# Sums of squares in two parts for the norm product of a pipelined attention kernel

### Which function is being tuned?

```
q, k, v = split(x @ Wqkv)                # 16 heads of 64, float32
l2norm(t) = t / max(norm(t), 1e-12)      # over the 64 of a head
q, k = l2norm(q) * q_scale, l2norm(k) * k_scale
q, k = rotary(q), rotary(k)
out = softmax(mask(8 * q @ k.T)) @ v     # windows of 32, each sees the one before
```

### What was edited?

The sum of squares is copied by ScalarE into a rounded high part (type F32R), and GpSimd subtracts it to get a low part. The norm product becomes two matmuls of F32R operands that add into the same bank. On TensorE it moves from the end of the unit to behind the scores of the next one. To make room for the new tiles, the gated product of the feed-forward overwrites its input tile (`hh` becomes `gg`, with the waits that go with it), and some tiles of other stages change places; that part is cut here.

```diff
+        blocks_r = sbuf("blocks_r", 128, F32R)
+        sq_hi = sbuf("sq_hi", 2 * T, F32R)
+        sq_lo = sbuf("sq_lo", 2 * T, F32R)
...
             def norms(i):
-                need(pe, p["sqadd"], i + 1)
+                need(pe, p["sq_lo_pool"], i + 1)
                 need(pe, p["scale_dve"], i)
-                pe.matmul(bank[2][:, :], blocks_s[:, :], sqs[:, i % 2, :], start=True, stop=True).then_inc(p["n2_mm"], 1)
+                pe.matmul(bank[2][:, :], blocks_r[:, :], sq_hi[:, i % 2 * T:i % 2 * T + T], start=True, stop=False)
+                pe.matmul(bank[2][:, :], blocks_r[:, :], sq_lo[:, i % 2 * T:i % 2 * T + T], start=False, stop=True) \
+                    .then_inc(p["n2_mm"], 1)
...
                 if 0 <= un < NU:
                     scores(un)
+                if 0 <= i - 1 < 2 * NG:
+                    norms(i - 1)
                 if 0 <= i < 2 * NG:
                     project(i)
...
                     attend(un - 1)
-                if 0 <= i < 2 * NG:
-                    norms(i)
...
+            def square_high(i):
+                need(act, p["sqadd"], i + 1)
+                need(act, p["n2_mm"], i - 1)
+                act.activation(sq_hi[:, i % 2 * T:i % 2 * T + T], sqs[:, i % 2, :], ACT.Copy).then_inc(p["sq_hi_act"], 1)
...
                     turned_out(un - 1)
+                if 0 <= i < 2 * NG:
+                    square_high(i)
+                if 0 <= un - 1 < NU:
                     heads_out(un - 1)
...
             def square_sum(i):
                 need(pool, p["sq_act"], i + 1)
-                need(pool, p["n2_mm"], i - 1)
+                need(pool, p["sq_lo_pool"], i - 1)
                 pool.tensor_tensor(sqs[:, i % 2, :], sqb[:, i % 2, 0, :], sqb[:, i % 2, 1, :], ALU.add).then_inc(p["sqadd"], 1)
+
+            def square_low(i):
+                need(pool, p["sq_hi_act"], i + 1)
                 need(pool, p["n2_mm"], i - 1)
+                at_ = slice(i % 2 * T, i % 2 * T + T)
+                pool.tensor_tensor(sq_lo[:, at_], sqs[:, i % 2, :], sq_hi[:, at_].bitcast(F32), ALU.subtract) \
+                    .then_inc(p["sq_lo_pool"], 1)
...
                     normalise(un)
                 if 0 <= i < 2 * NG:
                     rotate(i)
+                    square_low(i)
                 next_weights(n, u)
```

More of the change, by code:

```diff
@@ L103, in program @@
         xraw = sbuf("xraw", T)
-        ARENA = 38300
+        ARENA = 36136
         arena = sbuf("arena", ARENA)
@@ L157, in program @@
         gg = take(3 * T).rearrange("p (j t) -> p j t", j=3)
-        hh = take(3 * T).rearrange("p (j t) -> p j t", j=3)
         at[0] = phase_at
@@ L166, in program @@
         h2b = take(B * (T + 1)).rearrange("p (b t) -> p b t", b=B)
-        traw = take(4 * C)
         tmix = take(2 * 8 * C).rearrange("p (x c) -> p x c", x=2)
@@ L172, in program @@
         wfull = take(T)
-        rwx = take(NTOK).rearrange("p (b t) -> p b t", b=B)
+        rwflat = take(NTOK)
+        rwx = rwflat.rearrange("p (b t) -> p b t", b=B)
+        maskf = rwflat[:, 0:2 * 512]
         m_runs = [take(T + 1) for _ in range(2)]
@@ L182, in program @@
         bvs = [take(T) for _ in range(2)]
-        kkb = take(4 * T).rearrange("p (x t) -> p x t", x=4)
+        kkflat = take(4 * T)
+        kkb = kkflat.rearrange("p (x t) -> p x t", x=4)
+        traw = kkflat[:, 0:4 * C]
         rrs = [take(T) for _ in range(2)]
-        maskf = take(2 * 512)
         at[0] = phase_at
@@ L216, in program @@
         ew2_s = take(E * H2).rearrange("p (e f) -> p e f", e=E)
+        ht = take(2 * 2 * T).rearrange("p (s h t) -> p s h t", s=2, h=2)
         assert at[0] <= phase_at
@@ L221, in program @@
         otok = take(NTOK).rearrange("p (m c) -> p m c", c=C)
-        ht = take(2 * 2 * T).rearrange("p (s h t) -> p s h t", s=2, h=2)
         sel = wq_hi[:, 0:DK * 128].rearrange("p (i h r) -> p i h r", i=DK, h=NH)
@@ L240, in program @@
                   "max_dve sub_dve sum_dve rec_dve rot_dve scale_dve resid_dve fxc_dve fmul_dve xh_dve hh_dve fres_dve "
-                  "split_hi split sqadd rotadd norm_pool xs_lo_pool")
+                  "split_hi split sqadd sq_hi_act sq_lo_pool rotadd norm_pool xs_lo_pool")
         wqkv_in, wo_in, w1_in, w2_in, lp_in = sem("wqkv_in"), sem("wo_in"), sem("w1_in"), sem("w2_in"), sem("lp_in")
@@ L574, in down @@
                 for j, (f0, fn) in enumerate(FT):
-                    mm = pe.matmul(bank[7][:, :], w2_s[0:fn, j, :], hh[0:fn, j, :], start=(j == 0), stop=(j == 2))
+                    mm = pe.matmul(bank[7][:, :], w2_s[0:fn, j, :], gg[0:fn, j, :], start=(j == 0), stop=(j == 2))
                 mm.then_inc(p["fy_mm"], 1)
@@ L873, in gelu @@
                     need(act, p["fg_mm"], 3 * m + j + 1)
-                    need(act, p["hh_dve"], 3 * m)
+                    need(act, p["fy_mm"], m)
                     act.activation(gg[0:fn, j, :], bank[(7, 3, 4)[j]][0:fn, :], ACT.Gelu,
@@ L1049, in _ @@
             dve.tensor_copy(identb[:, :], ident_s[:, :])
+            dve.tensor_copy(blocks_r[:, :], blocks_s[:, :])
             dve.tensor_copy(maskb[:, :], maskf)
@@ L1273, in gated @@
                 need(dve, p["fa_mm"], 3 * m + j + 1)
-                need(dve, p["fy_mm"], m)
-                dve.scalar_tensor_tensor(hh[0:fn, j, :], bank[(7, 3, 7)[j]][0:fn, :],
+                dve.scalar_tensor_tensor(gg[0:fn, j, :], bank[(7, 3, 7)[j]][0:fn, :],
                                          lp[0:fn, m // B, L_B1A + j:L_B1A + j + 1], gg[0:fn, j, :],
@@ L1434, in square_sum @@
                 need(pool, p["sq_act"], i + 1)
+                need(pool, p["sq_lo_pool"], i - 1)
+                pool.tensor_tensor(sqs[:, i % 2, :], sqb[:, i % 2, 0, :], sqb[:, i % 2, 1, :], ALU.add).then_inc(p["sqadd"], 1)
+            def square_low(i):
+                need(pool, p["sq_hi_act"], i + 1)
                 need(pool, p["n2_mm"], i - 1)
-                pool.tensor_tensor(sqs[:, i % 2, :], sqb[:, i % 2, 0, :], sqb[:, i % 2, 1, :], ALU.add).then_inc(p["sqadd"], 1)
+                at_ = slice(i % 2 * T, i % 2 * T + T)
+                pool.tensor_tensor(sq_lo[:, at_], sqs[:, i % 2, :], sq_hi[:, at_].bitcast(F32), ALU.subtract) \
+                    .then_inc(p["sq_lo_pool"], 1)
             def rotate(i):
```

### What did one profiled run look like?

The page is one execution under the profiler, slowest core; times in us unless marked ns, Lnnn a source line. Parts: engine busy times, 40 slices in busy tenths (PEclk is TensorE's granted clock), DMA queues, the critical chain, the costliest instruction groups (busy, mean ns, idle before and its releaser), DMA issues.

```text
span 2174.6 us, 59059 instructions
## 1 busy us (share of the span) xinstructions
PE 1912.4 (88%) x23984; PEld 1231.2 (57%) x24176; DVE 1636.6 (75%) x2426; ACT 1318.4 (61%) x2295; POOL 1180.0 (54%) x1044
## 2 busy tenths in 40 slices
PE   5327799999999999999998999999999999878997
PEld 2103566666666666666665666656666666525775
DVE  4686777778778777878777877777777877547997
ACT  3133666776676666666676666766667666545443
POOL 3001666576555765557755677555675655302764
PEclk8658999999999999999999999999999999989999
DMA  3000454334544444434444443444434443210000
GB/s 119 0 0 10 106 140 100 96 94 106 132 99 98 99 114 133 99 92 103 104 118 106 104 103 97 107 129 99 99 91 108 104 100 94 65 50 1 1 1 20
DMA packets 110937, 187.11 MB, mean 86 GB/s; under 512 B 25679, under 2 KB 43725, under 8 KB 109773
## 3 DMA queue, kind: packets, MB, share of 16 engines
q1 hardware_dynamic: 110668, 183.32, 33.6%
HBM read 21.76 MB, written 1.05 MB: 10 GB/s over the span
## 4 chain that ended last, share of the span: by engine, by line
PE 56%; ACT 18%; DVE 13%; issue 6%; DMA 4%; SPq 2%; POOL 1%; another core or an unknown queue 0%; DVEq 0%; ACTq 0%; POOLq 0%
PE bank L523 9%; PE bank L534 8%; PE bank L467 6%; PE bank L494 6%; PE bank L442 4%; ACT arena L851 4%; DMA arena<-xres 3%; DVE arena L1219 3%; PE bank L444 3%; PE bank L443 3%; ACT arena L845 2%; PE bank L702 2%; PE bank L692 2%; ACT arena L826 2%; ACT arena L827 2%
## 5 line engine op out<-in xcount | busy, mean ns | idle before, releaser
L1219 DVE SCALAR_TENSOR_TENSOR arena<-bank,arena 128x512 f32<-128x512 f32 x768 | 516.0, 735 | 1.4 <-ACT arena L827 1.0
L1436 POOL TENSOR_TENSOR arena<-arena 128x512 f32<-128x512 f32 x192 | 244.0, 1271 | 454.1 <-ACT arena L827 454.1
L1446 POOL TENSOR_TENSOR arena<-arena 128x512 f32<-128x512 f32 x192 | 246.8, 1286 | 284.9 <-DVE arena L1219 284.9
L857 ACT ACTIVATE arena<-bank 128x512 f32<-128x512 f32 x192 | 114.7, 597 | 352.1 <-PE bank L523 352.1
L1233 DVE TENSOR_REDUCE arena<-bank 128x8 f32<-128x512 f32 x192 | 132.3, 689 | 244.2 <-remote 244.2
L523 PEld LDWEIGHTS bank<-arena 128*64 128x64 f32 x6144 | 198.3, 140 | 200.9 <-ACT arena L851 121.1
L523 PE MATMUL bank<-arena 128*64 128x64 f32 x6144 | 225.0, 227 | 52.5 <-ACT arena L851 52.5
L494 PEld LDWEIGHTS bank<-arena 128*32 128x32 f32 x12288 | 180.3, 110 | 147.4 <-issue 146.5
L1447 POOL TENSOR_TENSOR arena<-arena 128x512 f32<-128x512 f32 x192 | 257.4, 1340 | 0.0
L1227 DVE SCALAR_TENSOR_TENSOR arena<-bank,arena 128x1024 f32<-128x1024 f32 x192 | 233.8, 1218 | 16.8 <-POOL arena L1447 12.5
L1451 POOL TENSOR_TENSOR arena<-arena 128x512 f32<-128x512 f32 x192 | 200.5, 1044 | 63.8 <-DVE arena L1243 63.8
(11 more groups left out here) (242 smaller groups left out, 3674.0 us busy)
## 6 DMA issues: line engine op xcount, KB each, us to landing
arena<-arena SPq DMA_DIRECT2D x384, 128.0 KB, 2.3
arena<-arena SPq DMA_DIRECT2D x768, 64.0 KB, 2.0
arena<-arena SPq DMA_DIRECT2D x96, 384.0 KB, 3.4
arena<-in_wqkv SPq DMA_DIRECT2D x6, 1536.0 KB, 8.4
arena<-arena SPq DMA_DIRECT2D x96, 96.0 KB, 3.6
arena<-in_wo SPq DMA_DIRECT2D x6, 512.0 KB, 5.4
xraw<-xres SPq DMA_DIRECT2D x24, 128.0 KB, 3.2
arena<-xres SPq DMA_DIRECT2D x24, 128.0 KB, 3.2
```

The costliest lines, as they stand in the source:

```text
L1219: ins = dve.scalar_tensor_tensor(t4[:, o, :], bank[a][:, :], lp[:, pi // GROUPS // B, gain:gain + 1], rot_s[:, at_ + t, :], ALU.mult, ALU. ...
L1436: pool.tensor_tensor(sqs[:, i % 2, :], sqb[:, i % 2, 0, :], sqb[:, i % 2, 1, :], ALU.add).then_inc(p["sqadd"], 1)
L1446: pool.tensor_tensor(dst[:, 0, :], t4[:, 0, :], t4[:, 1, :], ALU.subtract)
```

### How fast was the old version?

| | |
|---|---|
| median of 3 runs | 2172.61 us (2169.93 to 2174.42) |
| profiled execution | 2176.45 us, span 2174.6 us |
| TensorE matmul (PE) busy | 1912.4 us, 88% |
| VectorE (DVE) | 1636.6 us, 75% |
| ScalarE (ACT) | 1318.4 us, 61% |
| GpSimd (POOL) | 1180.0 us, 54% |
| L467, the norm product, PE busy | 220.3 us, 384 records of 656 ns (two for each product) |
| chain that ended last | PE 56%, ACT 18%, DVE 13%, issue 6% |

### Did it help?

The edit cost 34.5% of the run time.

The changed kernel takes 2924.55 us (2918.21 to 2928.42) against 2173.52 us before in the same series: 1.3452 times as long, 95% interval 1.3417 to 1.3488, so 751 us more. The profiled execution has a span of 2916.4 us.

The account below looks back on a forecast made before the run. The prediction took a longer loop through GpSimd's low part as the bound: 11.4 us a unit in place of 7.7. Over 192 units that added 520 to 710 us, put at 670, giving 2845 us, range 2760 to 2960.

Parts of the forecast that it names:

- this loop: GpSimd makes the low part after both rotate steps, and its product stands ahead of the next project: 11.4 us instead of 7.7.
- The terms of the loop: Product 0.47 us, 1.77 until the squares, 7.77 until the rotate steps end, low part 1.29, handover 0.1: 11.4 us.
- the clock: On TensorE, a clock that falls while it idles would add to the 670 us; no size was given.
- The upper bound of the addition: If none of the row work hides in TensorE's new wait, 192 units cost 192 x 3.7 = 710 us more.
- the addition to the old average of 8.71 us: Extra time over 192 units, put at 670 us, between 520 (all row work hides) and 710 (none does).
- The output projection on TensorE hides: Row work on TensorE and VectorE was to hide in TensorE's new wait; no separate size was given.
- The GELU on the loop: GELU and row statistics run on ScalarE between norm and squares, so they stay on the loop; no separate size.
- The high part fits into ScalarE's wait: On ScalarE, making the high part was to fit into its wait for attend; no size was given.
- the price of the other side: Low part there when scores end, TensorE's 0.6 us a unit counts in full: 115 us go, to 2058 us; faster 3%.

### Why was the prediction right, and where its sum was off?

The forecast was slower, at 2845 us within 2760 to 2960; the kernel measured 2924.55 us, 79 us above the point.

**The main cause is the place of the low part in GpSimd's list: behind the two rotate steps, while TensorE waits for it ahead of the next project.** In the kernel before, the rotate steps ended 1.84 us into the next project and nothing there waited for them. After the change TensorE idles 561.4 us ahead of the norm product until the low part lands. With the low part put ahead of the rotate steps, and nothing else altered, the kernel took 2255.85 us: 669 of the 751 us went, and the idle time fell to 25.1 us. The prediction named this loop: norm product, project, squares, rotation, rotate steps, low part, and the norm product again.

The Trainium skill (TensorE: Matmul & The Clock Gate, in the section on the array as 16 sub-arrays of 32x32) calls GpSimd strictly first in, first out for each of its Q7 cores. The trace agrees: the last of the low part's inputs is done at 1282.95 us, and it starts at 1287.22, when the rotate step ahead of it ends.

**The terms of the loop.** It was summed to 11.4 us from durations of the old trace. The shortest of the changed kernel's usual units, at the full clock, measured 11.17 us. From the squares to the end of the rotate steps 7.77 us was forecast and 7.73 measured, for the low part 1.29 and 1.26, from its end to the norm product 0.1 and 0.06. From the norm product to the squares 0.47 + 1.77 = 2.24 us was forecast, and 3.27 measured in a unit after a long wait.

**The term that was mis-sized is the clock.** The prediction said that a clock which falls while TensorE idles "would add to it", and put no price in its point. In the new wait TensorE does nothing for 3.5 us and then runs at a granted clock of 0.50, with passes every 0.43 us in place of 0.23, on the very stretch that the loop goes through. With twelve extra products put into that wait the passes came every 0.23 us and the kernel took 2842.19 us, so the clock cost at least about 82 us, which is the size of the distance to the point. The upper bound of the addition failed for the same reason: it was 710 us, if none of the row work (the output projection and the feed-forward) hides in the wait, where the units grew by 3.86 x 192 = 741 us.

That the kernel with the extra products comes within 3 us of 2845 us is partly luck, as two smaller misses cancel. Its loop takes 11.17 us in place of the summed 11.4, and its units average (2533.9 - 211.4) / 191 = 12.16 us, so that 0.99 us a unit lie above the loop; the 670 us that were forecast as the addition to the old average of 8.71 us leave about 0.8 (8.71 + 670 / 192 - 11.4). The output projection on TensorE hides, as forecast: the three units of a row that hold it took 8.6 us each before, 0.9 above the plain unit of 7.7 us, and take 11.17, 11.17 and 11.63 us in that kernel (medians of the rows). The unit with ScalarE's GELU is 4.5 us above the loop there, where it was 3.1 us above the plain unit before.

The Trainium skill (TensorE: Matmul & The Clock Gate, Part 1) says of this clock that "the default state is throttled, and activity releases the throttle". The two runs agree: more activity, with the same wait for GpSimd, gave the faster kernel.

**The GELU on the loop was right and is the second cause.** The prediction kept ScalarE's GELU and row statistics on the loop, since they stand between the norm and the squares. The unit with the GELU took 15.67 us after the change (median of the rows), 4.5 us above the loop. With the low part first, the kernel was still 82 us slower than before; with the GELU moved ahead of the reciprocal norm as well it took 2172.29 us, the time of the kernel before (0.9994, 0.9976 to 1.0011). With the old undivided product moved behind the scores, and no split at all, the kernel took 2290.58 us, 117 us more than before.

**The high part fits into ScalarE's wait: right.** ScalarE's idle time ahead of its copy of the attention output fell from 352.1 to 233.9 us, by 118 us; the 192 copies to the high part take 192 x 0.63 = 121 us. In one unit of the changed kernel 0.59 us of that wait were still left after the high part.

**The step that missed is the price of the other side.** The prediction said that, if the low part is there when the scores end, TensorE's saving counts in full and 2058 us result. The kernel with the low part ahead of the rotate steps, in which it mostly was there, took 2255.85 us, and with the GELU moved too 2172.29 us. The saved 0.6 us of TensorE a unit, 115 us in all, shows up in no run as a gain on the kernel before; in the moved place the split, with the tiles that moved for it, is worth 2290.58 - 2255.85 = 35 us. In the kernel with both moves the saving turned into waits: TensorE's busy time is 1804.5 us against 1912.4 before, 108 us less, while it idles 97.1 us ahead of attend (52.5 before), 37.6 ahead of the gate products (6.1), 37.9 ahead of the norm product (9.9) and 57.0 ahead of the mean of a row (41.5), together 120 us more. Which of these waits would have to go for a gain was not tried.

### What carries over to other kernels?

When work is moved to an earlier waiter, follow its input back through the in-order list of the engine that makes it: what stands ahead of it there becomes part of the loop, however idle that engine is on average. A step that others wait for goes ahead of steps that nobody waits for yet, and long side work (here the GELU with its table loads) goes ahead of the step that got later. A new wait of TensorE is to be priced with the slow passes behind it, not only with its length.

### What was not expected of the hardware?

More work made TensorE's chain faster: 2304 extra products of 512 columns in the wait took 82 us off the kernel, and brought the granted clock of the profiled run from 0.870 to 0.955. Not every wait had a price: units of 11.17 us, with the full clock, and of 12 to 13 us stand in the same row. In one row of eight, waits ahead of the norm product of 1.48, 2.47 and 2.59 us were followed by passes every 0.23 us, and waits of 2.88, 3.28, 3.34, 3.56 and 3.68 us by passes every 0.43 us, at once or a few passes later. Elsewhere single waits of 3.34 us escaped too, and why was not settled.
